# Strip 0 of a two-step graph convolution: one queue for adjt, first sums into padding columns, a shorter warming up

## What was changed

ScalarE's queue now loads all of `adjt`'s strip 0 beyond the diagonal block (columns 128 to 1354), and SyncE's queue no longer loads its last 84 columns. The sums of strip 0's first three pieces go straight into two padding columns of the strip and one of `AT`; the addition of three partial sums in an instruction of its own is gone, and the last piece is one column wider. The memset of `AT`'s padding covers two columns per strip instead of one. The second part of the warming up has 11 matmuls instead of 14.

```diff
-    CUT = 1270
...
-    WARM, WARM2 = 8, 14
+    WARM, WARM2 = 8, 11
...
-        sums = sb("sums", [P, 3])
...
-        pad_done = sem("pad_done")
...
-            sp.dma_start(AT[:, 0, CUT:N], adjt[0:P, CUT:N]).then_inc(ct_here[2], 16)
             load_x(0)
...
-            for c, (c0, c1) in enumerate(((P, 512), (512, SW), (SW, CUT))):
+            for c, (c0, c1) in enumerate(((P, 512), (512, SW), (SW, N))):
                 act.dma_start(AT[:, 0, c0:c1], adjt[0:P, c0:c1]).then_inc(ct_here[c], 16)
...
-            nc.vector.memset(AT[:, :, N:N + 1], 0.0).then_inc(zeroed, 1)
+            nc.vector.memset(AT[:, :, N:NP], 0.0).then_inc(zeroed, 1)
...
                 for c, (c0, c1) in enumerate(chunks(d)):
-                    if c1 < N:
-                        total = sums[:, c:c + 1] if d == 0 else ring_strip(d, p, N, N + 1)
+                    if d == 0 and c == 2:
+                        dve.wait_ge(zeroed, 1)
+                        total = AT[:, 0, N:N + 1]
+                    elif c1 < N:
+                        total = ring_strip(d, p, N + c, N + c + 1)
                     else:
                         total = deg[:p, k:k + 1]
-                        c1 = N + 1
+                        c1 = N + 2 if d == 0 else N + 1
                         dve.wait_ge(s_done, s_count(d) - 1)
-                        if d == 0:
-
-                            nc.vector.tensor_scalar(ring_strip(0, P, N, N + 1), sums[:, 0:1], sums[:, 1:2],
-                                                    sums[:, 2:3], ALU.add, ALU.add).then_inc(pad_done, 1)
-                            dve.wait_ge(pad_done, 1)
-                            dve.wait_ge(zeroed, 1)
                     other = AT[:p, k, c0:c1]
                     if d == 0:
                         piece = max(0, c - 1)
                         dve.wait_ge(ca_here[piece], 16)
-                        dve.wait_ge(ct_here[piece], 32 if piece == 2 else 16)
+                        dve.wait_ge(ct_here[piece], 16)
```

## The computation

```python
A = (adj + adj.T) * 0.5            # 1354 x 1354
A = A + eye
deg = A.sum(1)
dinv = where(deg > 0, deg ** -0.5, 0)
L = dinv[:, None] * A * dinv[None, :]
y = (adj @ L) @ x                  # x is 1354 x 512
out = layernorm(x + y)             # eps 1e-5
```

## Where the time went without the edit

| | |
|---|---|
| time, median of 3 runs | 173.09 us (173.02 to 173.56) |
| profiled execution: its time, its span | 172.96 us, 171.2 us |
| TensorE matmul busy | 165.1 us (96%) |
| VectorE busy | 106.2 us (62%) |
| ScalarE busy | 53.2 us (31%) |
| DMA share, span 3 to 24 us, per stretch | 0.94 to 1.11 |
| TensorE records per us, 2 to 6 us and 7 to 9 us | 6 to 7, then 12 |
| SyncE's DMA queue | 8832 packets, 24.03 MB, 41.1% of 16 engines' span |
| ScalarE's DMA queue | 432 packets, 0.58 MB, 1.0% of 16 engines' span |

### One profiled run, no edit

One profiled execution on the slowest core, in us unless ns is written; L12 is line 12 of the kernel. 1 busy time (PEld: TensorE's weight loads), 2 busy tenths in 40 slices (PEclk: granted clock), 3 DMA queues, 4 the chain that ended last, 5 costly groups with the idle time before them and its releaser, 6 DMA issues.

```text
span 171.2 us, 2314 instructions
## 1 busy us (share of the span) xinstructions
PE 165.1 (96%) x849; PEld 145.0 (85%) x849; DVE 106.2 (62%) x208; ACT 53.2 (31%) x76; POOL 23.5 (14%) x42
## 2 busy tenths in 40 slices
PE   6999999999999999999999999999999999999990
PEld 6988888888888888999988888889999988888880
DVE  6798996978998239285146178455312347677542
ACT  2144444434442339282137221111132311110002
POOL 2213431432441000000000011010000001211101
PEclk9999999999999999999999999999999999999999
DMA  5999999999982900003002004311210001441111
GB/s 158 400 413 412 406 407 411 409 244 289 413 235 60 298 0 0 4 13 84 0 0 59 16 0 123 123 61 65 68 56 0 0 4 61 123 123 61 61 65 63
DMA packets 9276, 24.77 MB, mean 145 GB/s; under 512 B 1302, under 2 KB 1814, under 8 KB 9264
## 3 DMA queue, kind: packets, MB, share of 16 engines
q1 hardware_dynamic: 8832, 24.03, 41.1%
q10 hardware_dynamic: 432, 0.58, 1.0%
HBM read 20.32 MB, written 2.88 MB: 136 GB/s over the span
## 4 chain that ended last, share of the span: by engine, by line
PE 96%; DVE 1%; POOL 0%; issue 0%; ACT 0%; POOLq 0%; ACTq 0%
PE bank L766 12%; PE bank L768 12%; PE bank L767 12%; PE bank L829 10%; PE bank L838 10%; PE bank L833 10%; PE bank L779 7%; PE bank L777 7%; PE bank L778 7%; PE bank L763 4%; PE bank L773 2%; PE bank L772 2%; PE bank L789 2%; PE bank L784 1%; PE bank L783 1%
## 5 line engine op out<-in xcount | busy, mean ns | idle before, releaser
L483 ACT ACTIVATE w_hi<-AT 128x640 fp32r<-128x640 f32 (+1 forms) x21 | 15.5, 742 | 42.8 <-PE bank L768 30.9
L766 PE MATMUL bank<-u_hi,w_hi 128*128 128x512 f32 (+1 forms) x65 | 25.3, 389 | 0.0
L768 PE MATMUL bank<-u_hi,w_lo 128*128 128x512 f32 (+1 forms) x65 | 25.1, 386 | 0.0
L767 PE MATMUL bank<-u_lo,w_hi 128*128 128x512 f32 (+1 forms) x65 | 25.1, 386 | 0.0
L637 DVE TENSOR_TENSOR w_lo<-AT,w_hi 128x640 fp32r<-128x640 f32 (+1 forms) x21 | 17.2, 823 | 10.2 <-ACT w_hi L483 10.1
L396 POOL TENSOR_TENSOR rstd<-mv,mhalf 128x1 f32<-128x1 f32 x11 | 6.0, 550 | 109.6 <-DVE mv L657 109.6
L829 PE MATMUL bank<-v_hi,w_hi 128*128 128x512 f32 x72 | 17.9, 391 | 0.0
L838 PE MATMUL bank<-v_hi,w_lo 128*128 128x512 f32 x72 | 17.8, 389 | 0.0
L833 PE MATMUL bank<-v_lo,w_hi 128*128 128x512 f32 x72 | 17.8, 389 | 0.0
L833 PEld LDWEIGHTS bank<-v_lo,w_hi 128*128 128x128 f32 x72 | 13.5, 188 | 2.8
L838 PEld LDWEIGHTS bank<-v_hi,w_lo 128*128 128x128 f32 x72 | 13.5, 188 | 2.9
(11 more groups left out here) (94 smaller groups left out, 292.3 us busy)
## 6 DMA issues: line engine op xcount, KB each, us to landing
AT<-in_adjt SPq DMA_DIRECT2D x9, 677.0 KB, 16.8
xs<-in_x SPq DMA_DIRECT2D x21, 256.0 KB, 4.4
ring_early<-in_adj SPq DMA_DIRECT2D x7, 677.0 KB, 17.2
out<-xs SPq DMA_DIRECT2D x11, 256.0 KB, 2.0
ring_own<-in_adj SPq DMA_DIRECT2D x2, 677.0 KB, 11.3
ring_own<-in_adj SPq DMA_DIRECT2D x2, 256.0 KB, 3.9
t_hi<-t_hi SPq DMA_DIRECT2D x2, 253.9 KB
ring_own<-in_adj SPq DMA_DIRECT2D x1, 338.5 KB
```

Of the source, the lines that this page charges most:

```text
L483: nc.scalar.activation(at_part(w_hi, n), at_source(n), ACT.Copy).then_inc(h_hi_done, 1)
L766: nc.tensor.matmul(dst, hi, v_high, start=first, stop=False)
L767: nc.tensor.matmul(dst, hi, v_low, start=False, stop=False)
L768: return nc.tensor.matmul(dst, lo, v_high, start=False, stop=last)
```

## A guess before measuring

The prediction took TensorE, busy 96% of the span, as the bound, with time won only by supplying its first strips sooner. 173.09 - 0.25 = 172.84 gave a forecast of 172.8 us, range 172.45 to 173.2.

## On the chip

The edit hardly moved the run time (+0.19%).

The changed kernel took 173.54 us (median of 22 runs, 173.14 to 173.83) against 173.06 us (median of 22, 172.88 to 173.65): ratio 1.0019, 95% interval 1.0013 to 1.0026. That is 0.33 us slower (0.0019 * 173.06; the means of the two sets of runs are 0.35 us apart, the medians 0.48), small but clear of the noise. The profiled execution took 173.56 us with a span of 171.8 us.

The account below looks back on a forecast made before the run.

Parts of the forecast that it names:

- TensorE wins only what adjt's strip 2 gains: Strip 1: no slack before the third weights, so most of the 0.45 to 0.5 us earlier start doesn't last.
- Perhaps 0.1 to 0.3 us are saved by the 128 small packets: DMA engines: 128 packets of 336 B go, 8 per engine, costing at most 0.5 us; the fixed part is saved.
- 0.31 us leave the chain to the first scale, so the first strip starts at 8.50: Strip 0: VectorE's separate addition goes, so 8.76 - 0.31 + 0.05 = 8.50, against 8.99 before.
- 173.09 - 0.25: Whole kernel: the time before less the gain gives 172.84 us, bounded at about 172.6 by the earlier start.
- The last piece of adjt's strip 0 lands late: ScalarE's queue: 165 KB piece over half a microsecond late pushes strips 0 and 1 back, about 173.7 us; slower 0.08.

## Afterwards

### Why the prediction was wrong

**The main cause.** The change takes one instruction out of VectorE's program (207 instead of 208). With that, VectorE's last fetch of instructions, an 8 KB packet that holds one DMA engine for 0.49 us, moves from about 168.0 us to about 169.6 us, directly in front of the last store, which then lands in 2.3 us instead of 2.0. The kernel ends when that store has landed, so 0.3 us are added, and 0.33 us were measured (ratio 1.0019). In all four kernels with 207 VectorE instructions the last fetch on this queue starts at 169.4 to 169.7 us and the store takes 2.3 us; in all four with 208 or 210 it starts at 167.9 to 168.2 and the store takes 2.0. Two earlier fetches on the same queue move along (from about 23 to 25 us and from 81 to 83), which is why I take them for VectorE's. With three tiny instructions put into an idle stretch of VectorE, and nothing else changed, the fetch was back at 167.9 us, the store at 2.0 us and the ratio to the kernel before at 1.0000 (0.9987 to 1.0013). With the sums into padding columns alone, the part that drops the instruction, the fetch and the store moved as in the changed kernel, and the ratio was 1.0032 (1.0021 to 1.0043). The profiled executions of the kernels before and after differ by more, 0.6 us of span; the other 0.28 us come from a late first strip, which is discussed below. That the store is late because its part on one DMA engine stands behind the packet is read from the times and the thin tail; the views don't name the engine.

**"TensorE wins only what adjt's strip 2 gains": right.** Strip 1's third set of matmuls needs the scaled strip's low parts, which VectorE writes only after its sums of strip 2, and there is no slack between them. With 11 warming-up matmuls alone TensorE began its first strip at 8.95 us, waited 0.38 us for the low parts, and began strip 2 at 20.22, against 20.06 before. With the changed kernel and an extra load that nothing reads on SyncE's queue it began at 8.79, waited 0.45 us and began strip 2 at 20.13. What sets this is the landing of `adjt`'s strip 2, for which VectorE waited 0.33 us in the first of these.

**"Perhaps 0.1 to 0.3 us are saved by the 128 small packets": the term that was the whole gain, and not shown.** With the load changed alone, VectorE began strip 2's sums at 14.84 us, against 14.85, and the ratio was 0.9991 (0.9981 to 1.0001): 0.16 us by its middle, none by its end. With the whole change and three tiny instructions more, so that the store landed in 2.0 us, the ratio was 1.0000, where a gain of 0.25 us would be 0.9986. This is the mis-sized step on the side of the gain.

**"0.31 us leave the chain to the first scale, so the first strip starts at 8.50": mis-sized too.** Without the addition VectorE waits for `adjt`'s last piece of strip 0. Its last sums started at 6.89 us with the sums alone, at 7.04 with the whole change and three tiny instructions more, and at 7.48 in the changed kernel, against 7.09 before: 0.20 us sooner at best. The first weight load came at 9.31 in the changed kernel, and at 8.76 at the earliest in any kernel.

**"173.09 - 0.25": the step that failed.** The sum took what the front gains off the whole time: it ended with strip 1 and took for granted that all behind it would only be shifted. It put the end of the kernel at nothing, without a reason, where the runs showed 0.3 us at the last store (2.3 us instead of 2.0). The end wasn't looked at: whether something that isn't in the kernel's text, a fetch, stands near the last store, and whether the number of instructions would move it. The fetch of before was in the trace, 0.7 us ahead of the store's issue.

**"The last piece of adjt's strip 0 lands late": it happened in the profiled execution, and was not the main cause.** The prediction gave 173.7 us for this way, near the measured 173.54, but that is chance. That piece took 5.71 us there and made the first matmul start 0.32 us late (9.34 against 9.02), which by the last matmul was still 0.28 us. But the same 165 KB took 5.2, 5.1 and 5.3 us in three other kernels, the changed kernel with SyncE's load put back waited for its last piece until 7.37 us all the same, and the load changed alone cost nothing (0.9991). The profiled execution showed a real delay; that it isn't in the medians is argued from these ratios, since the other executions have no trace.

What stays open: why one instruction moves the fetch by 1.6 us; why the sums alone lost 0.55 us (0.0032 * 173.1) where the store explains 0.3, a late first strip explaining the rest in its one profiled execution only; and what the shorter warming up costs (11 matmuls alone: ratio 1.0015, 1.0000 to 1.0031).

### What to carry to other kernels

When a span changes more than the last matmul does, read the end for itself: the landing time of the last store and what else is on the DMA queues then, instruction fetches among it. Here one instruction less on VectorE moved a fetch into the way of the transfer that sets the end, and three more moved it out, so an experiment that only adds idle instructions belongs beside any change worth a few tenths of a microsecond. And the largest delay in one profiled execution need not be what the medians lose; one part of the change run by itself tells the two apart.

### What the runs showed that I had not expected

The fetches of instructions are few and large: the page before counts 7 packets with 0.11 MB (16 KB each) on one such queue and 5 with 0.04 MB (8 KB each) on the other, and names no wait for them; what they cost here was as traffic. The Trainium skill, "Advanced Engine Details and Errata", section "ISA Cache", gives 16 KB as the size of a cache line; the trace agrees on one queue, and the other, with VectorE's fetches, has 8 KB.

The 16 KB fetches, which I take for TensorE's since they move with the number of warming-up matmuls, moved as well. With 14 matmuls the seventh came at 162.3 to 162.7 us; with 11 it is seen in two of five profiles, at 172.4 and 172.7 us, behind the last store and the end of the span, and in the other three not at all. Whether this is why the time beyond the span grew with 11 matmuls (1.92 us on average against 1.80) isn't shown.

The second warming up doesn't take the same time in every execution. Its 22 records took 2.83, 2.85, 3.08, 3.19 and 3.55 us in the five kernels with 11 matmuls, and 28 records 3.77, 3.96 and 4.21 us in those with 14. The records come at about half the rate at first, and the step falls at another moment each time. TensorE in stretches of 0.5 us (us, busy and records, clock, DMA share, GB/s), in the kernel before and then in the changed kernel with the extra load that nothing reads:

```profile
6.00:6.50 0.50, 0.50 (x4) 1.00 1.09 359
6.50:7.00 0.50, 0.50 (x7) 1.00 1.13 421
```

```profile
6.50:7.00 0.50, 0.50 (x5) 1.00 1.17 418
7.00:7.50 0.50, 0.50 (x4) 1.00 1.01 412
7.50:8.00 0.50, 0.50 (x7) 1.00 1.00 412
```

The step from 4 or 5 records to 7 comes at 6.5 us in one and at 7.5 us in the other (at 6.0 us in the changed kernel), while the clock column says 1.00 (2.4 GHz) in all of these rows, so here the records tell more than that column. With 14 matmuls the first strip can therefore start behind the warming up as early as 9.02 us or as late as 9.45 us.
